# Two float16 bit patterns per edge instead of three small integers in a counting sort on TensorE

## The chip, the cores and the metric

The kernel runs on one core of a Trainium2 chip, in one launch. The metric is device time in microseconds (us), the median of several runs. In the profile PE is TensorE (PEld its weight loads), DVE is VectorE, ACT is ScalarE, POOL is GpSimd and SP the engine that issues most of the DMAs; each runs its own list of instructions in order and meets the others at semaphores.

## The reference

Two graph layers over 100,000 nodes and 25,000 edges, all rows 128 float32 wide. The edges come sorted by destination.

```python
# layer 0: per relation r (16 of them) the mean of x[src] over the edges of type r into a node
out = einsum('nri,rio->no', mean_by(dst, type)(x[src]), W_rel) + x @ W_root + bias
x1  = layernorm(x + relu(out))
# layer 1: messages along the edges, summed at dst, then an update of every node
h        = relu(concat(x1[src], x1[dst], edge_attr) @ msg_W1 + msg_b1)
messages = h @ msg_W2 + msg_b2
agg      = segment_sum(messages, dst)
u        = relu(concat(x1, agg) @ upd_W1 + upd_b1) @ upd_W2 + upd_b2
x2       = layernorm(x1 + layernorm(x1 + u) * gamma + beta)
```

## The kernel before

The nodes are worked in 98 units of 1024 rows (128 partitions, 8 rows each), the edges as rows of tiles of 128. Edges are first put in order of their type, in 216 chunks of 128 slots (27,648 slots, some of them empty), since a chunk of one type needs one weight matrix. The products of a chunk are stored in slot order (`ya_d`), and a two-pass counting sort on the chip brings the slots back into order of the destination: pass 1 sorts by the low 8 bits of the destination, pass 2 by the rest. The program runs in these stages:

- Preparation to about 95 us: constants, the slot of each edge by its type, histograms.
- Phase 0: 49 units of layer 0 without the edges' sums (load 512 KB of `x`, 8 transposes on PE, root product, layer norm on DVE, two stores of 512 KB), while POOL scatters the edge records to their slots.
- Loop 1 (27 batches of 8 chunks) and loop 2 (25 batches): in each iteration one batch of the sort, one step of four chunks of the edge products, and one unit of the nodes, woven together (`phase1` of each engine).
- A short chain of sums that links the sorted edges to segments, then phase 2 (the nodes of layer 1 with the edges of layer 0) and phase 3 (the edges of layer 1).

One batch of the sort goes so. DVE copies the batch's numbers out of the staging tile (`kst`, line 1448: key and three values for 8 chunks) and compares the key with a row 0, 1, 2, ... in float16: that gives 8 one-hots `oh` (line 1456). PE multiplies them with triangular matrices into running counts, four matmuls a chunk (`rank_chunk`), and ACT reads each edge's rank out of the product (line 1080). One iteration later DVE splits the ranks into row and column (`place`, lines 1463 to 1468), and builds for every chunk the one-hot of the row, times a value, 128 wide (`ohlo`, line 1477, once per value that is moved), and the one-hot of the column, 196 wide (`ohhi`, line 1479). PE's `move_chunk` multiplies them, one matmul per value, and so adds each value to its place in a PSUM table. The numbers are small integers that float16 holds: an edge carries three (the low part of slot and destination, the high part of both, the top of the slot). Between the passes DVE takes the next key out of the table, and after pass 2 it puts slot and destination together again.

The order of the work in an iteration is written out by hand. On DVE: stage the relation numbers (`wsel`, which lets SP load the next four weight matrices) and `kst`; `oh`; the reciprocal of the last unit's deviations (`d_rs`, line 1375); `place`; moves of chunks 0 and 1; the sum of the unit; moves 2 and 3; the unit's normalisation; moves 4 to 7; its statistics. On PE: rank of chunk 0, transposes of the gathered rows (`xs`), rank 1, the product with the relation's weights, move 0, rank 2, moves 1 and 2, rank 3, move 3, then the first half of the next unit's transposes (`dx`), rank 4, move 4, the second half, rank 5, move 5, the root product in two halves between ranks 6 and 7 and moves 6 and 7. On SP: four weight loads, the load of the next unit's `dx`, two stores of the finished unit, the store of the last step's products to `ya_d`. On POOL: four gathers of `edge_attr` into `ya` (each pair of buffers is free when its `ya_d` store has landed), four gathers of `x` into `xs`.

On ACT the square root `d_sd`, on which `d_rs` waits, stands behind the last chunk's rank of the iteration before:

```python
            def phase1(b, i, u, width, batches, chunks0):
                d_deviation(u.back(1))
                ...
                for t in range(8):
                    rank_chunk(b, t, width, batches, chunks0)
```

Of the kernel before, what the change touches and what calls it, by code (L numbers as in the profile page):

```python
# [13 lines left out]
P = 128  # L14
# [42 lines left out]
def build(nc, A, out):  # L57
# [20 lines left out]
    with ctx:  # L78
        here = [ctx]

        def sb(name, shape, dt=F32):
            return here[0].enter_context(nc.sbuf_tensor(name, shape, dt))
# [94 lines left out]
        w_f = sb("w_f", [P, 3, HT])  # L177
        k1 = sb("k1", [P, 4, HT])
        k2 = sb("k2", [P, 4, 8 * Q2])

# [32 lines left out]
        with ExitStack() as sorting:  # L213
            here[0] = sorting
            ya = [sb(f"ya{i}", [P, 4, YA]) for i in range(2)]
            oh = [sb(f"oh{i}", [P, 8, HIGH], F16) for i in range(2)]
            kst = [sb(f"kst{i}", [P, 4, 8]) for i in range(2)]
            rank = [sb(f"rank{i}", [P, 8]) for i in range(2)]
            rank_i = sb("rank_i", [P, 8], I32)
            lohi_i = sb("lohi_i", [P, 2, 8], I32)  # L220
            lohi = sb("lohi", [P, 2, 8])
            with ExitStack() as here[0]:
                wide_a = sb("wide_a", [P, R * EC])
                wide_b = sb("wide_b", [P, R * HT])
            with ExitStack() as here[0]:
                parts = [sb(f"part{i}", [P, EC, a], F16) for i, a in enumerate((16, 16, TOP, 16))]
                flat_h = [sb(f"flat_h{i}", [TOP, a * 16]) for i, a in enumerate((16, TOP))]
            here[0] = sorting
            ohhi = [sb(f"ohhi{i}", [P, 4, EC], F16) for i in range(2)]
            ohlo = [sb(f"ohlo{i}", [P, 4, 3 * P], F16) for i in range(2)]  # L230
            xs = [sb(f"xs{i}", [P, 4, D]) for i in range(2)]
            xsT = sb("xsT", [P, 4 * P])
            wt = [sb(f"wt{i}", [P, 4, D]) for i in range(2)]
# [347 lines left out]
        def _(pool):  # L581
# [117 lines left out]
        def _(pe):  # L699
# [117 lines left out]
            def move_chunk(b, t, batches, chunks0):  # L817
# [6 lines left out]
                put(perm_ps[0][:, 0:EC], low[:, 0:P], high)  # L824
                more(perm_ps[0][:, EC:2 * EC], low[:, P:2 * P], high)
                put(perm_ps[1][:, 0:EC], low[:, 2 * P:3 * P], high).then_inc(r_moved, 1)

# [399 lines left out]
        def _(dve):  # L1227
# [67 lines left out]

            cp(w_i[:, 0, :], slot_i[:, 0, :])
            ts(w_i[:, 1, :], slot_i[:, 0, :], 3, None, ALU.logical_shift_right)
            link(ts(w_i[:, 2, :], slot_i[:, 0, :], 5, None, ALU.logical_shift_right))
            ts(slot_i[:, 0, :], w_i[:, 0, :], 7, None, ALU.bitwise_and)
            link(ts(slot_i[:, 1, :], w_i[:, 1, :], 3, None, ALU.bitwise_and))  # L1300
            ts(slot_f[:, 0, :], slot_i[:, 0, :], 256.0, None, ALU.mult)
            ts(slot_f[:, 1, :], slot_i[:, 1, :], 512.0, None, ALU.mult)
            link(cp(slot_f[:, 2, :], w_i[:, 2, :]))

# [109 lines left out]
            ts(w_i[:, 1, :], w_i[:, 0, :], LOW - 1, None, ALU.bitwise_and)  # L1414
            ts(w_i[:, 2, :], w_i[:, 0, :], 8, None, ALU.logical_shift_right)
            link(ts(w_f[:, 0, :], trec[:, :, 1], 0.0, None, ALU.is_gt))
            link(cp(w_f[:, 1, :], w_i[:, 1, :]))
            stt(out=k1[:, 0, :], in0=w_f[:, 1, :], scalar=1.0, in1=w_f[:, 0, :], op0=ALU.add, op1=ALU.mult)
            tt(k1[:, 1, :], w_f[:, 1, :], slot_f[:, 0, :], ALU.add)
            link(cp(w_f[:, 2, :], w_i[:, 2, :]))  # L1420
            link(tt(k1[:, 2, :], w_f[:, 2, :], slot_f[:, 1, :], ALU.add))
            ts(k1[:, 0, :], k1[:, 0, :], -1.0, None, ALU.add)
            tt(k1[:, 1, :], k1[:, 1, :], w_f[:, 0, :], ALU.mult)
            tt(k1[:, 2, :], k1[:, 2, :], w_f[:, 0, :], ALU.mult)
            link(tt(k1[:, 3, :], slot_f[:, 2, :], w_f[:, 0, :], ALU.mult))

# [43 lines left out]
            def moves(b, some, batches, b0):  # L1470
# [42 lines left out]
            dve.wait_ge(r_moved, 8 * (Q1 + Q2))  # L1513
            cp(s_f[:, 0:2, :], perm_ps[0][:, 0:2 * EC].rearrange("p (q c) -> p q c", q=2))
            link(cp(s_f[:, 2, :], perm_ps[1][:, 0:EC]))
            link(cp(s_i[:, 0:2, :], s_f[:, 0:2, :]))
            ts(s_i[:, 2, :], s_i[:, 0, :], 8, None, ALU.logical_shift_right)
            link(ts(s_i[:, 3, :], s_i[:, 1, :], 9, None, ALU.logical_shift_right))
            link(cp(s_g[:, 0:2, :], s_i[:, 2:4, :]))
            ts(s_i[:, 2, :], s_i[:, 0, :], LOW - 1, None, ALU.bitwise_and)  # L1520
            link(ts(s_i[:, 3, :], s_i[:, 1, :], 511, None, ALU.bitwise_and))
            cp(s_g[:, 2:4, :], s_i[:, 2:4, :])
            link(stt(out=s_f[:, 0, :], in0=s_g[:, 1, :], scalar=8.0, in1=s_g[:, 0, :], op0=ALU.mult, op1=ALU.add))
            link(stt(out=s_f[:, 1, :], in0=s_f[:, 2, :], scalar=32.0, in1=s_f[:, 0, :], op0=ALU.mult, op1=ALU.add))
# [355 lines left out]
```

## Time and profile before

| what | value |
|---|---|
| median of 3 runs | 2822.36 us (2818.17 to 2825.91) |
| the profiled execution | 2819.54 us |
| its span, first to last instruction | 2817.8 us |
| mean granted clock of TensorE | 0.939 |
| busy: PE, DVE, ACT, POOL | 2307.7, 2434.6, 1564.6, 1691.7 us |
| most instructions' group on DVE by time | `ohlo`, line 1477: 327.9 us in 1248 |

The busy shares are means over stages with different limits, so a stage is read by itself: the busy time of each engine in it against its length, then the waits of the engine with the least idle time, then what the others wait for. In a timeline a bracket at the end of a row says how long the engine had been idle before that instruction and what released it.

### The profile page before, as it was taken

Reading aid. Unit: us, or ns where it says so; the run is one execution under the profiler, and the core shown is the slowest. Engines: PE = TensorE matmul, PEld = TensorE weight load, DVE = VectorE, ACT = ScalarE, POOL = GpSimd, SP = SyncE. Lnnn points to the kernel's source line nnn. Section 1 sums busy time; section 2 is a strip of 40 time slices with the busy share of each in tenths; the row PEclk is TensorE's granted clock in tenths of the full one; section 3 lists DMA queues with packets and bytes.
Section 4 is the critical chain, followed back from the end, with each engine's and each line's share of the span. In section 5 each row is a group of like instructions: output and inputs, shape, how many; then the busy total and the mean of one; then the engine's idle time right before and its main releaser. Section 6 shows DMA issues by size and latency. Waiting matters only on the chain. (4 is left out here: it accounts for less than half of the span.)

```text
span 2817.8 us, 66935 instructions
## 1 busy us (share of the span) xinstructions
PE 2307.7 (82%) x15087; PEld 1765.8 (63%) x15087; DVE 2434.6 (86%) x10654; ACT 1564.6 (56%) x5159; POOL 1691.7 (60%) x1641
## 2 busy tenths in 40 slices
PE   0677776887777888875899999999999969999997
PEld 0555555665555555553777777777777757777775
DVE  7588887999999899998899999999999967877876
ACT  0122222444443444442788888888888845555555
POOL 4777303555555555555466666666666657777775
PEclk9877787989998999997999999999999989999999
DMA  0266664545555555556466666666666545555553
GB/s 28 96 233 229 238 238 159 189 169 176 189 170 184 182 168 176 171 171 123 139 209 205 209 209 207 217 201 216 202 219 208 191 139 147 147 145 145 146 141 81
DMA packets 336731, 494.00 MB, mean 175 GB/s; under 512 B 52893, under 2 KB 248470, under 8 KB 336654
## 3 DMA queue, kind: packets, MB, share of 16 engines
q1 hardware_dynamic: 282062, 391.88, 42.4%
q0 software_dynamic: 54592, 101.31, 13.6%
q14 instruction: 55, 0.45, 0.1%
q8 instruction: 22, 0.36, 0.0%
HBM read 262.65 MB, written 235.32 MB: 177 GB/s over the span
## 5 line engine op out<-in xcount | busy, mean ns | idle before, releaser
L1080 ACT ACTIVATE junk<-bank,neg_off 128x256 bf16<-128x256 f32 (+1 forms) x416 | 219.1, 527 | 341.4 <-PE bank L704 337.3
L615 POOL DMA_INDIRECT ya<-in_edge_attr,trec x216 | 206.1, 954 | 319.0 <-DMA ya_d<-ya 268.4
L615 POOL DMA_INDIRECT xs<-in_x,trec x216 | 272.2, 1260 | 190.5 <-DMA trec<-trec_d 125.0
L701 PE MATMUL bank<-ident,dx 128*128 128x128 f32 x1568 | 257.8, 303 | 115.1 <-DMA dx<-in_x 66.0
L1477 DVE TENSOR_SCALAR ohlo<-iota,lohi,kst 128x128 f16<-128x128 f16 x1248 | 327.9, 331 | 3.8
L1033 ACT ACTIVATE dT<-bank 128x512 f32<-128x512 f32 x196 | 117.1, 597 | 362.6 <-PE bank L701 362.5
L1136 ACT ACTIVATE dx<-ds,nm,rs 128x128 f32<-128x128 f32 x784 | 312.1, 483 | 6.2 <-DVE nm L1624 2.1
L618 POOL DMA_INDIRECT x_d<-ax,last_idx x196 | 234.8, 1198 | 92.0 <-issue 71.1
L615 POOL DMA_INDIRECT xd<-in_x,x_idx x196 | 186.2, 950 | 171.5 <-DVE as L1690 120.7
L701 PEld LDWEIGHTS bank<-ident,dx 128*128 128x128 f32 x1568 | 192.8, 154 | 153.6 <-issue 88.2
L704 PE MATMUL bank<-ohhi,ohlo 128*128 128x196 f16 x1244 | 182.0, 258 | 119.8 <-DVE ohhi L1479 118.6
L618 POOL DMA_INDIRECT trec_d<-rec,t_i x196 | 205.0, 1046 | 100.0 <-issue 62.1
L615 POOL DMA_INDIRECT ya_s<-ya_d,ya_idx x196 | 193.6, 988 | 90.4 <-issue 59.3
L618 POOL DMA_INDIRECT out<-bo,first_idx x196 | 195.8, 999 | 80.7 <-issue 70.2
L704 PE MATMUL bank<-u2c,duT 128*128 128x128 f32 x1568 | 223.3, 285 | 16.0 <-ACT duT L1106 14.9
L615 POOL DMA_INDIRECT bsrc<-x_d,src_idx x196 | 189.7, 968 | 73.9 <-issue 58.6
L704 PEld LDWEIGHTS bank<-ohhi,ohlo 128*128 128x128 f16 x1244 | 104.3, 101 | 189.7 <-DVE ohhi L1479 171.6
L1113 ACT ACTIVATE junk<-bank 128x128 bf16<-128x128 f32 x784 | 205.6, 296 | 25.7 <-DVE dw L1609 25.1
L1384 DVE SCALAR_TENSOR_TENSOR dx<-ds,d_rs,beta 128x128 f32<-128x128 f32 x784 | 214.3, 345 | 4.2
L704 PEld LDWEIGHTS bank<-u2c,duT 128*128 128x128 f32 x1568 | 189.8, 191 | 43.1 <-ACT duT L1106 33.9
L1633 DVE SCALAR_TENSOR_TENSOR ds<-dw,rs,dx 128x128 f32<-128x128 f32 x784 | 211.5, 343 | 0.0
L891 PE MATMUL bank<-dT,u1c 128*128 128x512 f32 x392 | 201.0, 595 | 0.0
(352 smaller groups left out, 6649.6 us busy)
## 6 DMA issues: line engine op xcount, KB each, us to landing
dx<-in_x SPq DMA_DIRECT2D x98, 512.0 KB
x_d<-dx SPq DMA_DIRECT2D x98, 512.0 KB, 2.8
x_nodes<-dx SPq DMA_DIRECT2D x98, 512.0 KB, 3.8
dx<-x_nodes SPq DMA_DIRECT2D x98, 512.0 KB
out<-dx SPq DMA_DIRECT2D x98, 512.0 KB
ya_d<-ya SPq DMA_DIRECT2D x54, 520.0 KB, 4.7
wt<-in_L_gnn_W_rel SPq DMA_DIRECT2D x216, 64.0 KB
prev_r<-prev_d SPq DMA_DIRECT2D x98, 128.0 KB
```

The lines of the kernel that those rows point to most:

```text
L615: pool.indirect_dma_start(dst, None, table, bass.IndirectOffsetOnAxis(at, 0)).then_inc(s, 16)
L618: pool.indirect_dma_start(table, bass.IndirectOffsetOnAxis(at, 0), src, None, bounds_check=last, oob_is_err=False).then_inc(s, 16)
L701: return pe.transpose(ps, rows_, ident[0:n, 0:n])
L704: return pe.matmul(ps, a, b, start=False, stop=False, skip_group_check=True)
L891: pe.matmul(fU_ps[:, :], u1c[:, :], dT[:, h, :], start=True, stop=True).then_inc(f_u_ps, 1)
L1033: return act.activation(dst, src, ACT.Copy)
L1080: act.activation(junk[:, t % 2, 0:width], rank_ps[t % 2][:, 0:width], ACT.Relu, bias=neg_off[:, 0:1], accum_out=rank[b.slot][:, t:t + 1]). ...
L1113: ins = act.activation(junk[:, h, t * D:t * D + D], fV_ps[h][:, t * D:t * D + D], ACT.Square, scale=float(D) ** -0.5, accum_out=stats[:, 4 ...
L1136: ins = act.activation(do[u.slot][:, t, :], dr[u.slot][:, t, :], ACT.Identity, bias=nm3[:, t:t + 1], scale=rs[:, 8 + t:9 + t])
L1384: ins = stt(out=dx1[u.slot][:, t, :], in0=ds[u.slot][:, t, :], scalar=d_rs[:, t:t + 1], in1=beta[:, :], op0=ALU.mult, op1=ALU.add)
L1477: ts(ohlo[t // 4][:, t % 4, q * P:q * P + P], iota16[:, 0:P], lohi[:, 0, t:t + 1], kst[b.slot][:, 1 + q, t:t + 1], ALU.is_equal, ALU.mult)
L1633: ins = stt(out=dr[u.slot][:, t, :], in0=dw[:, t, :], scalar=rs[:, t:t + 1], in1=dx1[u.quarter][:, t, :], op0=ALU.mult, op1=ALU.add)
```

## The change

Each edge now carries two numbers. The first is a float16 whose low 15 bits are slot + 1024 and whose sign bit is bit 0 of the destination (to which 256 is added, as before); the second holds that sum's bits from bit 2 on, plus 1024, with bit 1 as its sign. With 1024 added neither pattern is a subnormal number, and the largest exponents stay below infinity. DVE puts the patterns together with integer operations and reads them as float16 (`halves` takes the lower half of every 32-bit word); the multiplication with the one-hots and the sum in PSUM keep them exactly. So `ohlo` has two parts instead of three, `kst` three rows instead of four, `move_chunk` two matmuls instead of three, and the taking apart after each pass is written anew. The preparation of the slot's parts (8 instructions) becomes one addition; POOL zeroes two rows of `s_i`, since only the lower halves are written later, and less of `k2`.

```diff
+        def halves(a):
+            return a.bitcast(F16).rearrange("p (c k) -> p c k", k=2)[:, :, 0]
...
-            pool.memset(k2[:, 1:4, :], 0.0)
+            pool.memset(k2[:, 1:3, :], 0.0)
+            pool.memset(s_i[:, 0:2, :], 0)
...
                 put(perm_ps[0][:, 0:EC], low[:, 0:P], high)
-                more(perm_ps[0][:, EC:2 * EC], low[:, P:2 * P], high)
-                put(perm_ps[1][:, 0:EC], low[:, 2 * P:3 * P], high).then_inc(r_moved, 1)
+                more(perm_ps[0][:, EC:2 * EC], low[:, P:2 * P], high).then_inc(r_moved, 1)
...
-            cp(w_i[:, 0, :], slot_i[:, 0, :])
-            ts(w_i[:, 1, :], slot_i[:, 0, :], 3, None, ALU.logical_shift_right)
-            link(ts(w_i[:, 2, :], slot_i[:, 0, :], 5, None, ALU.logical_shift_right))
-            ts(slot_i[:, 0, :], w_i[:, 0, :], 7, None, ALU.bitwise_and)
-            link(ts(slot_i[:, 1, :], w_i[:, 1, :], 3, None, ALU.bitwise_and))
-            ts(slot_f[:, 0, :], slot_i[:, 0, :], 256.0, None, ALU.mult)
-            ts(slot_f[:, 1, :], slot_i[:, 1, :], 512.0, None, ALU.mult)
-            link(cp(slot_f[:, 2, :], w_i[:, 2, :]))
+            link(ts(slot_i[:, 1, :], slot_i[:, 0, :], CODE, None, ALU.add))
...
-            ts(w_i[:, 2, :], w_i[:, 0, :], 8, None, ALU.logical_shift_right)
+            ts(w_i[:, 2, :], w_i[:, 0, :], 1, 15, ALU.bitwise_and, ALU.logical_shift_left)
...
+            link(tt(w_i[:, 2, :], w_i[:, 2, :], slot_i[:, 1, :], ALU.bitwise_or))
             ts(k1[:, 0, :], k1[:, 0, :], -1.0, None, ALU.add)
+            tt(k1[:, 1, :], halves(w_i[:, 2, :]), w_f[:, 0, :], ALU.mult)
+            link(ts(w_i[:, 1, :], w_i[:, 0, :], 2, None, ALU.logical_shift_right))
...
                     after(dve, r_moved, b.n * 8 + t - 7 + 8 * b0)
-                    for q in range(3):
+                    for q in range(2):
                         ts(ohlo[t // 4][:, t % 4, q * P:q * P + P], iota16[:, 0:P], lohi[:, 0, t:t + 1],
                            kst[b.slot][:, 1 + q, t:t + 1], ALU.is_equal, ALU.mult)
...
             dve.wait_ge(r_moved, 8 * Q1)
-            cp(k2[:, 1:3, 0:EC], perm_ps[0][:, 0:2 * EC].rearrange("p (q c) -> p q c", q=2))
-            link(cp(k2[:, 3, 0:EC], perm_ps[1][:, 0:EC]))
+            cp(halves(s_i[:, 0, :]), perm_ps[0][:, EC:2 * EC])
+            link(cp(k2[:, 1:3, 0:EC], perm_ps[0][:, 0:2 * EC].rearrange("p (q c) -> p q c", q=2)))
             dve.sem_inc(r_first, 1)
-            link(cp(s_i[:, 0, :], k2[:, 2, 0:EC]))
-            link(ts(s_i[:, 1, :], s_i[:, 0, :], 511, None, ALU.bitwise_and))
-            link(ts(k2[:, 0, 0:EC], s_i[:, 1, :], -1.0, None, ALU.add))
+            link(ts(s_i[:, 2, :], s_i[:, 0, :], 0x7FFF, 6, ALU.bitwise_and, ALU.logical_shift_right))
+            link(ts(k2[:, 0, 0:EC], s_i[:, 2, :], float(-CODE // 64 - 1), None, ALU.add))
...
             dve.wait_ge(r_moved, 8 * (Q1 + Q2))
-            cp(s_f[:, 0:2, :], perm_ps[0][:, 0:2 * EC].rearrange("p (q c) -> p q c", q=2))
...
+            for q in range(2):
+                ins = cp(halves(s_i[:, q, :]), perm_ps[0][:, q * EC:q * EC + EC])
...
```

On DVE, the first moves of a batch in loop 1, before the change (`lohi` holds row and column of the ranks, `ds` is the unit's sum):

```order
L1468 CAST lohi<-lohi_i 128x16
L1477 TENSOR_SCALAR ohlo<-iota,lohi,kst 128x128 x3
L1479 TENSOR_SCALAR ohhi<-iota,lohi 128x196
L1477 TENSOR_SCALAR ohlo<-iota,lohi,kst 128x128 x3
L1479 TENSOR_SCALAR ohhi<-iota,lohi 128x196
L1348 SCALAR_TENSOR_TENSOR ds<-bank,dx 128x512 x2
```

The same place of DVE's list after the change:

```order
L1467 CAST lohi<-lohi_i 128x16
L1476 TENSOR_SCALAR ohlo<-iota,lohi,kst 128x128 x2
L1478 TENSOR_SCALAR ohhi<-iota,lohi 128x196
L1476 TENSOR_SCALAR ohlo<-iota,lohi,kst 128x128 x2
L1478 TENSOR_SCALAR ohhi<-iota,lohi 128x196
L1346 SCALAR_TENSOR_TENSOR ds<-bank,dx 128x512 x2
```

Each chunk's run of three `ohlo` is a run of two; nothing else moved.

On PE, from the first half of a unit's transposes (`ident,dx`) over the rank (`oh`) and move (`ohhi,ohlo`) of chunk 4 to the second half, in loop 1 before the change:

```order
L701 MATMUL bank<-ident,dx 128x128 x4
L704 MATMUL bank<-oh,rank_a 128x256
L704 MATMUL bank<-oh,rank_b 128x256
L704 MATMUL bank<-oh,rank_c 128x256
L704 MATMUL bank<-oh,ones 128x256
L704 MATMUL bank<-ohhi,ohlo 128x196 x3
L701 MATMUL bank<-ident,dx 128x128 x4
```

The same place of PE's list after it:

```order
L707 MATMUL bank<-ident,dx 128x128 x4
L710 MATMUL bank<-oh,rank_a 128x256
L710 MATMUL bank<-oh,rank_b 128x256
L710 MATMUL bank<-oh,rank_c 128x256
L710 MATMUL bank<-oh,ones 128x256
L710 MATMUL bank<-ohhi,ohlo 128x196 x2
L707 MATMUL bank<-ident,dx 128x128 x4
```

The move has two matmuls instead of three; the transposes and ranks stand in the same places.

## Rows read from the trace of the kernel before

**Rows 1.** Busy time by stretch: phase 0, loop 1, loop 2 (columns named).

```profile
core 0: us, PE busy (x) PEld busy (x) DVE busy (x) ACT busy (x) POOL busy (x), PEclk, DMA share, GB/s
95.00:447.00 352.00, 265.66 (x1692) 203.68 (x1691) 290.80 (x1337) 74.08 (x149) 171.14 (x176) 0.78 0.61 218
447.00:904.00 457.00, 358.02 (x2571) 272.17 (x2571) 417.19 (x2025) 181.87 (x572) 248.49 (x223) 0.90 0.53 177
...
915.00:1308.00 393.00, 316.14 (x2203) 215.92 (x2204) 363.03 (x1714) 181.11 (x503) 216.33 (x196) 0.98 0.55 168
```

**Rows 2.** Groups of the page: busy us, mean ns, idle before and releaser.

```profile
L1477 DVE TENSOR_SCALAR ohlo<-iota,lohi,kst 128x128 f16<-128x128 f16 x1248 | 327.9, 331 | 3.8
...
L704 PE MATMUL bank<-ohhi,ohlo 128*128 128x196 f16 x1244 | 182.0, 258 | 119.8 <-DVE ohhi L1479 118.6
```

**Rows 3.** DVE in order of time, loop 1: start, length, what, idle before.

```profile
645.68 0.18 DVE L1448 COPY kst<-k 128x32 f32 x1
...
647.56 0.20 DVE L1375 RECIPROCAL d_rs<-d_sd 128x8 f32<-128x8 f32 x1
...
658.09 0.75 DVE L1477 TENSOR_SCALAR ohlo<-iota,lohi,kst 128x128 f16<-128x128 f16 x3
658.76 0.26 DVE L1479 TENSOR_SCALAR ohhi<-iota,lohi 128x196 f16<-128x196 f16 x1
...
661.86 0.18 DVE L1448 COPY kst<-k 128x32 f32 x1 [0.16 <-issue]
...
664.59 0.20 DVE L1375 RECIPROCAL d_rs<-d_sd 128x8 f32<-128x8 f32 x1 [0.76 <-issue]
```

**Rows 4.** PE in order of time: move 4, next unit's transposes, move 4 again.

```profile
639.98 0.43 PE L704 MATMUL bank<-ohhi,ohlo 128*128 128x196 f16 x3 [0.64 <-DVE ohhi L1479]
...
655.18 1.11 PE L701 MATMUL bank<-ident,dx 128*128 128x128 f32 x4 [0.98 <-DMA dx<-in_x]
...
656.94 0.70 PE L704 MATMUL bank<-ohhi,ohlo 128*128 128x196 f16 x3
```

**Rows 5.** ACT in order of time: the read of chunk 7's rank, two iterations.

```profile
645.43 0.19 ACT L1080 ACTIVATION_READ_ACCUMULATOR junk<-bank,neg_off 128x1 f32 x1
...
664.18 0.19 ACT L1080 ACTIVATION_READ_ACCUMULATOR junk<-bank,neg_off 128x1 f32 x1
```

**Rows 6.** SP in order of time: the load of the next unit.

```profile
650.55 0.34 SPq L426 DMA_DIRECT2D dx<-in_x  x1
```

**Rows 7.** POOL in order of time: first gather of `ya`, a late one of `xs`.

```profile
662.12 0.94 POOL L615 DMA_INDIRECT ya<-in_edge_attr,trec  x1 [4.49 <-DMA ya_d<-ya]
...
670.87 2.33 POOL L615 DMA_INDIRECT xs<-in_x,trec  x1 [0.30 <-issue]
```

**Rows 8.** Waits in loop 1: us in total, times, longest.

```profile
DVE d_rs L1375 <- ACT d_sd L1047: 15.7, 7, 12.8
```

**Rows 9.** DVE in order of time, ends of loop 1 and loop 2.

```profile
904.60 0.57 DVE L1503 COPY k<-bank 128x392 f32<-128x392 f32 x1 [1.81 <-PE bank L704]
...
1290.93 0.17 DVE L1463 CAST rank_i<-rank 128x8 int32<-128x8 f32 x1 [3.71 <-ACT junk L1080]
```

**Rows 10.** POOL in order of time, last iterations of loop 2.

```profile
1266.76 0.94 POOL L615 DMA_INDIRECT ya<-in_edge_attr,trec  x1 [5.50 <-DMA ya_d<-ya]
```

**Rows 11.** PE in order of time, same place.

```profile
1280.87 0.66 PE L701 MATMUL bank<-ident,xs 128*128 128x128 f32 x4 [3.14 <-DMA xs<-in_x,trec]
```

**Rows 12.** DVE in order of time: slot preparation, then the taking apart after pass 2.

```profile
72.10 0.27 DVE L1296 COPY w_i<-slot_i 128x216 int32<-128x216 int32 x1
...
74.03 0.32 DVE L1305 CAST ones<-ones 128x128 f16<-128x128 f32 x1
...
1308.36 0.57 DVE L1514 COPY s_f<-bank 128x392 f32<-128x392 f32 x1 [0.44 <-PE bank L704]
...
1313.87 3.42 DVE L1533 TENSOR_TENSOR types_s<-s_f,cap 128x3136 f32<-128x3136 f32 x1
```

**Rows 13.** Phase 0 in order of time: a load of `dx` and its first use.

```profile
428.33 0.47 SPq L426 DMA_DIRECT2D dx<-in_x  x1
...
433.09 0.42 PEld L701 LDWEIGHTS bank<-ident,dx 128*128 128x128 f32 x4 [0.23 <-DMA dx<-in_x]
```

More of the change, by code:

```diff
@@ L19 @@
 LOW = 256
+CODE = 1024
 OFF = 32768.0
@@ L177, in build @@
         w_f = sb("w_f", [P, 3, HT])
-        k1 = sb("k1", [P, 4, HT])
-        k2 = sb("k2", [P, 4, 8 * Q2])
+        k1 = sb("k1", [P, 3, HT])
+        k2 = sb("k2", [P, 3, 8 * Q2])
         dx = [sb(f"dx{i}", [P, 8, D]) for i in range(2)]
@@ L216, in build @@
             oh = [sb(f"oh{i}", [P, 8, HIGH], F16) for i in range(2)]
-            kst = [sb(f"kst{i}", [P, 4, 8]) for i in range(2)]
+            kst = [sb(f"kst{i}", [P, 3, 8]) for i in range(2)]
             rank = [sb(f"rank{i}", [P, 8]) for i in range(2)]
@@ L229, in build @@
             ohhi = [sb(f"ohhi{i}", [P, 4, EC], F16) for i in range(2)]
-            ohlo = [sb(f"ohlo{i}", [P, 4, 3 * P], F16) for i in range(2)]
+            ohlo = [sb(f"ohlo{i}", [P, 4, 2 * P], F16) for i in range(2)]
             xs = [sb(f"xs{i}", [P, 4, D]) for i in range(2)]
@@ L1418, in _ @@
             stt(out=k1[:, 0, :], in0=w_f[:, 1, :], scalar=1.0, in1=w_f[:, 0, :], op0=ALU.add, op1=ALU.mult)
-            tt(k1[:, 1, :], w_f[:, 1, :], slot_f[:, 0, :], ALU.add)
-            link(cp(w_f[:, 2, :], w_i[:, 2, :]))
-            link(tt(k1[:, 2, :], w_f[:, 2, :], slot_f[:, 1, :], ALU.add))
+            link(tt(w_i[:, 2, :], w_i[:, 2, :], slot_i[:, 1, :], ALU.bitwise_or))
             ts(k1[:, 0, :], k1[:, 0, :], -1.0, None, ALU.add)
-            tt(k1[:, 1, :], k1[:, 1, :], w_f[:, 0, :], ALU.mult)
-            tt(k1[:, 2, :], k1[:, 2, :], w_f[:, 0, :], ALU.mult)
-            link(tt(k1[:, 3, :], slot_f[:, 2, :], w_f[:, 0, :], ALU.mult))
+            tt(k1[:, 1, :], halves(w_i[:, 2, :]), w_f[:, 0, :], ALU.mult)
+            link(ts(w_i[:, 1, :], w_i[:, 0, :], 2, None, ALU.logical_shift_right))
+            link(ts(w_i[:, 0, :], w_i[:, 0, :], 2, 14, ALU.bitwise_and, ALU.logical_shift_left))
+            link(ts(w_i[:, 1, :], w_i[:, 1, :], CODE, None, ALU.add))
+            link(tt(w_i[:, 2, :], w_i[:, 0, :], w_i[:, 1, :], ALU.bitwise_or))
+            link(tt(k1[:, 2, :], halves(w_i[:, 2, :]), w_f[:, 0, :], ALU.mult))
             def stage_types(i):
@@ L1513, in _ @@
             dve.wait_ge(r_moved, 8 * (Q1 + Q2))
-            cp(s_f[:, 0:2, :], perm_ps[0][:, 0:2 * EC].rearrange("p (q c) -> p q c", q=2))
[L1515 to L1524, printed above, removed]
+            for q in range(2):
+                ins = cp(halves(s_i[:, q, :]), perm_ps[0][:, q * EC:q * EC + EC])
+            link(ins)
+            link(ts(s_i[:, 2:4, :], s_i[:, 0:2, :], 0x7FFF, None, ALU.bitwise_and))
+            link(ts(s_i[:, 0:2, :], s_i[:, 0:2, :], 15, None, ALU.logical_shift_right))
+            link(cp(s_g[:, :, :], s_i[:, :, :]))
+            link(ts(s_f[:, 1, :], s_g[:, 2, :], float(-CODE), 0.0, ALU.add, ALU.max))
             cp(ya_idx[:, :], s_f[:, 1, :])
+            link(stt(out=s_f[:, 0, :], in0=s_g[:, 1, :], scalar=2.0, in1=s_g[:, 0, :], op0=ALU.mult, op1=ALU.add))
+            link(stt(out=s_f[:, 0, :], in0=s_g[:, 3, :], scalar=4.0, in1=s_f[:, 0, :], op0=ALU.mult, op1=ALU.add))
             ts(s_g[:, 0, :], s_g[:, 3, :], 0.0, None, ALU.is_gt)
-            link(stt(out=s_f[:, 0, :], in0=s_g[:, 3, :], scalar=float(LOW), in1=s_g[:, 2, :], op0=ALU.mult, op1=ALU.add))
-            link(ts(s_f[:, 0, :], s_f[:, 0, :], float(1 - LOW), None, ALU.add))
+            link(ts(s_f[:, 0, :], s_f[:, 0, :], float(1 - LOW - 4 * CODE), None, ALU.add))
             link(tt(key_f[:, 0, :], s_f[:, 0, :], s_g[:, 0, :], ALU.mult))
```

4 lines of the change are left out of this document (2 added, 2 removed).

## The prediction

> **What bounds the kernel now.** I read the busy time by stretch first. In loop 1 DVE is busy 417.19 of 457 us and in loop 2 363.03 of 393 (91% and 92%); PE has 78% and 80%, POOL 54% and 55%, and the DMA engines 0.53 and 0.55 of their time [rows 1]. So in both loops, where nearly all that changes lies, the question is what ends DVE's few waits. The groups come next: the instructions of line 1477 are DVE's largest, 1248 of them, and have almost no idle time ahead of them (3.8 us in all), while PE's moves wait 118.6 us for DVE [rows 2]. DVE sets the pace, PE follows it.
>
> Then one iteration in order of time, from one copy of `kst` to the next: 645.68 to 661.86, 16.18 us [rows 3]. In it DVE is once late for something: `d_rs` at 664.59 waited 0.76 us. It stands 1.88 us behind `kst` where nothing holds it (647.56). The waits of loop 1 name what it waits for, ACT's `d_sd`: seven times, 15.7 us, of which 12.8 are one wait of the loop's start [rows 8]. In ACT's list that instruction stands behind chunk 7's rank. So there is a second chain beside DVE's, and it is only just shorter. It goes from the iteration's start over SP's four weight loads to the issue of `dx`, 4.87 us behind `kst` (650.55) [rows 6]; the load lands and PE begins its transposes at 9.50 (655.18, after 0.98 us of waiting for that DMA); move 4 follows at 11.26 (656.94) [rows 4], and ACT has read chunk 7's rank at 18.69 (664.18 plus 0.19) [rows 5]. DVE wants it at 16.18 + 1.88 = 18.06. In the iteration before, move 4 at 639.98 waited for DVE, not for the load [rows 4], and from there to the end of the rank's read (645.62) it took 5.64 us, against 7.43 here [rows 4, 5]: the same matmuls at the two levels of TensorE's clock, whose mean in loop 1 is 0.90 and in loop 2 0.98 [rows 1].
>
> **The change, part by part.** *One `ohlo` fewer a chunk.* Three of them take 658.76 - 658.09 = 0.67 us from start to start [rows 3], 0.223 us each; the mean of 331 ns in the group [rows 2] overlaps with the next one's start. Loop 1 has 27 batches, loop 2 has 25, so 52 x 8 = 416 go: 92.9 us, 1.79 an iteration. If DVE alone decided, that would all be gained.
>
> This is where a page of the Trainium skill would give another number. The row says 0.223 us for 128 float16 elements. "VectorE: DVE Perf Modes", section "The TRN2 errata — SBUF-src ops pay a fixed extra latency per instruction", puts an SBUF operation at 58 cycles of 0.96 GHz plus the elements over the mode's factor; with its factor 4 for 16-bit tensor_scalar that is an estimate of 94 ns, and the sum by it would be 39 us. The rows, in which the pitch is measured with nothing waited for, disagree, and I go by them.
>
> *One move matmul fewer a chunk.* PE is not what DVE waits for except over the chain above. There three moves (4 to 6) lie between the load and chunk 7's rank; at 258 ns each, overlapped [rows 2], I take 0.1 us a matmul, 0.3 off the chain.
>
> *What is late next.* An iteration of 16.18 - 1.79 = 14.39 us wants chunk 7's rank at 14.39 + 1.88 = 16.27 behind its own `kst`. The load of `dx` hangs on the iteration's start and doesn't come earlier. With it at 9.50, the late one of rows 4, the first transposes and rank 4 take 1.76 us there at the low clock, some 1.2 at the full one (an estimate between half and all of it). At the full clock the rank is read at 9.50 + 1.2 + 5.64 - 0.3 = 16.04: no wait, with 0.23 to spare. At the low clock it is 9.50 + 1.76 + 7.43 - 0.4 = 18.29, which is 2.02 too late. A wait of DVE at `d_rs` lengthens that iteration, but not the next load's way, so the iteration after has that much more time: two neighbouring waits add up to the 2.02, about 1.0 an iteration where the clock stays low. Loop 1's mean of 0.90 is a fifth of its time at the low level: 27 x 0.2 x 1.0 = 5 us lost. Bounds: nothing lost, or all 27 at 1.0, 27 us. Loop 2, with 0.98, I leave at nothing; its bound is 21 iterations with a unit, another 21 us.
>
> POOL gets less air as well: `ya` at 662.12 waited 4.49 us for the store, and the last `xs` gather ends near 673.20 [rows 7]. The stores sit behind the normalisation, which four removed instructions (0.89 us) bring forward, so POOL's wait shrinks by 1.79 - 0.89 = 0.9, to 3.6. That hides it; the new `xs` come 0.9 later against PE's next iteration, at a place where PE then waits for `dx` anyway.
>
> *Where the pace isn't DVE's.* At loop 1's end DVE waits 1.81 us for PE [rows 9], which there works off the last unit behind its `dx`: of that batch's 1.79 us I count 0.4, so 1.4 are lost. In loop 2's last iterations no unit is left, DVE's iterations get short and the gathers decide: after its wait for a store at 1266.76 [rows 10] POOL goes from gather to gather, PE waits 3.14 us for `xs` at 1280.87 [rows 11], and DVE 3.71 for a rank at 1290.93 [rows 9]. Everything up to that store comes earlier; of the four and a half batches behind it, two and a half (4.5 us) and half of another (0.8) gain nothing: 5.3 lost.
>
> *Around the loops.* The slot's preparation, 72.10 to 74.03, 1.93 us [rows 12], becomes one instruction of about 0.32 (that of the 17 between 1308.36 and 1313.87, 5.51 us [rows 12]); PE, SP and the first unit wait for what DVE does behind it, so 1.6 come off. After pass 2 there are 13 instructions for 17, with ten links for eleven: 0.9 off. Between the passes four for five: 0.3 off. Ahead of loop 1 there are 14 for 13 and three links more: 0.6 on (bounds 0.3 and 1.3, all four at 0.32). Five of the new instructions read or write every second float16, a form that no row shows: I take them like their neighbours, with twice that (1.6 us more) and nothing (1.6 less) as bounds. POOL's memset of `s_i` comes long before anyone reads it; I cost it at nothing.
>
> The sum on the profiled execution: its 2819.54 us is its span of 2817.8 and 1.7 around it. 2819.5 - 92.9 + 5.0 + 1.4 + 5.3 - 1.6 - 0.9 - 0.3 + 0.6 = 2736.1. The median of the runs is 2.8 above the profiled one, so 2739; 2738 is written down.
>
> **Rivals.** *A, the chain behind `dx` decides (0.22).* The clock stays at the lower level through loop 1: 22 us more than I count, 2760; with loop 2 as well, 2781. For it: the waits are there already [rows 8], and the slack is 0.23 us. Against it: one in twelve of PE's 2571 matmuls in loop 1 goes [rows 1], but the iteration shrinks by a ninth, so PE's busy share rises. "TensorE: Matmul & The Clock Gate" of the Trainium skill, "HAM oscillation — how this bites in real kernels", says that waits on DMA between bursts put the array back to its slow clock, and each burst then begins there; loop 1, where PE waited for `dx` ahead of its slow stretch, agrees, and by that rule a shorter iteration with an unmoved load would give A its 2760.
>
> *B, the gathers decide (0.05).* If `xs` lands 2 us later than the time that PE can spare, half of that returns in each of some 46 iterations by the same alternation: 46 us less gain, 2784; one us late, 2761. For it: the tail shows the gathers as a bound [rows 10, 11]; against it: 4.49 us of POOL's waiting.
>
> *C, what is removed frees less than its pitch (0.03).* The instructions behind it would have to need time that the third `ohlo` now covers; at half the pitch 46 us of gain go and the time is 2784. Nothing in the rows speaks for it: runs of DVE instructions stand without a gap [rows 3]. By the page on VectorE named above it would be 2792.
>
> *D, slower (0.05).* The DMAs come closer together and `dx` lands later. The iteration is no shorter than before once DVE's two neighbouring waits add up to 2 x 1.79 us, that is with the rank at 19.85 and the transposes at 19.85 - 6.54 = 13.3 behind `kst`: a load of 8.4 us instead of the 4.6 between 650.55 and 655.18. Each us beyond costs half of it 46 times, 23 us; at 10 us the kernel takes 2859. Against it: phase 0 moves 218 GB/s with its DMA engines 0.61 busy [rows 1], and there a load still took 4.76 us from issue to use [rows 13]; the loops would reach about 177 x 16.18 / 14.39 = 199.
>
> **How the numbers follow.** My forecast has 0.65, with its own range from 2727 (nothing lost in loop 1's waits, and 6 us for runs that differ) to 2750 (half of loop 1 at the low clock, 8 us more, and 4 for the runs). A has 0.22, B 0.05, C 0.03, D 0.05. From 2724 to 2768 the range holds my case and the nearer half of A and B, eight in ten. About 0.3%, 8 us, is what a measurement of this kernel can tell from no change. A, B and C are all faster by more: faster 0.95; D gives 0.04 to slower, and the stretch of it near its threshold 0.01 to no change.
>
> **What would show it.** In the changed profile `ohlo` has 832 instructions and about 110 us less busy time by its group, the moves on PE 832 matmuls; `kst` follows `kst` after 14.4 us in most of loop 1 and a little more in loop 2, where `oh` is wider; phases 2 and 3 keep their length. Waits of `d_rs` for `d_sd` above 10 us in loop 1 beyond its start, or any in loop 2's middle, speak for A; PE waiting for `xs` in the loops' middle and DVE behind it for B; a pitch of `ohlo` that isn't 0.22 for C; transposes later than 11 us behind `kst` for D. The forecast is wrong if the iteration stays above 15.5 us or if the time lies outside the range.

## The result, and the profile after

| | before | after |
|---|---|---|
| median of the runs, us | 2820.44 (4 runs) | 2751.47 (4 runs) |
| ratio, 95% interval | | 0.9755 [0.9736, 0.9773] |
| profiled execution, its span, us | 2819.54, 2817.8 | 2749.65, 2747.9 |
| first `kst` of loop 1, us | 446.7 | 444.5 |
| loop 1 up to loop 2's first `kst`, us | 460.2 | 419.0 |
| loop 2's first two iterations, us | 29.6 | 30.8 |
| its next 18, us | 298.0 | 269.1 |
| its last five, up to `types_s`, us | 79.4 | 74.3 |
| `types_s` to the span's end, us | 1503.9 | 1510.2 |

The changed kernel is 69 us faster by the medians and 69.9 by the profiled executions. The prediction said 2738 for the median, 13 below what came, and 83.4 for the profiled gain. So the time lies in the stated range of 2724 to 2768, but 1.5 us above the 2727 to 2750 that the prediction gave its own case, and some 14 us of the expected gain are missing. A second profiled execution of the changed kernel (c0, below) gives 72.2 against a second one of before (b0).

The page of the changed kernel, with the lines that answer to those shown of before:

```profile
span 2747.9 us, 65677 instructions
PE 2259.6 (82%) x14671; PEld 1729.4 (63%) x14671; DVE 2337.5 (85%) x10227; ACT 1562.6 (57%) x5159; POOL 1663.3 (61%) x1642
...
L707 PE MATMUL bank<-ident,dx 128*128 128x128 f32 x1568 | 257.7, 303 | 147.8 <-DMA dx<-in_x 98.4
...
L1476 DVE TENSOR_SCALAR ohlo<-iota,lohi,kst 128x128 f16<-128x128 f16 x832 | 231.6, 331 | 3.8
...
L710 PE MATMUL bank<-ohhi,ohlo 128*128 128x196 f16 x830 | 141.8, 256 | 67.1 <-DVE ohhi L1478 66.4
```

`ohlo` has 832 instructions of the same 331 ns, where [rows 2] had 1248; the group's busy time fell by 96.3 us, not by the 110 that were predicted. PE's moves wait 66.4 us for DVE instead of 118.6. What has grown is PE's wait for `dx`, over the whole kernel from 66.0 to 98.4 us on that line.

The busy times by stretch (loop 1; the first two iterations of loop 2; its next 18):

```profile
core 0: us, PE busy (x) PEld busy (x) DVE busy (x) ACT busy (x) POOL busy (x), PEclk, DMA share, GB/s
445.00:863.00 418.00, 322.66 (x2358) 246.59 (x2358) 369.78 (x1812) 180.81 (x572) 238.82 (x223) 0.92 0.58 193
863.00:894.00 31.00, 25.81 (x148) 17.00 (x149) 21.73 (x105) 14.06 (x39) 15.61 (x15) 0.89 0.55 183
894.00:1163.00 269.00, 227.71 (x1545) 155.08 (x1544) 248.58 (x1186) 135.98 (x377) 156.67 (x144) 0.98 0.58 193
```

DVE is busy 88% of loop 1, where [rows 1] had 91%: it waits more than before. Two neighbouring iterations of loop 1 on DVE show for what:

```profile
655.40 0.18 DVE L1447 COPY kst<-k 128x24 f32 x1
...
657.28 0.20 DVE L1373 RECIPROCAL d_rs<-d_sd 128x8 f32<-128x8 f32 x1
...
658.13 0.54 DVE L1476 TENSOR_SCALAR ohlo<-iota,lohi,kst 128x128 f16<-128x128 f16 x2
658.58 0.27 DVE L1478 TENSOR_SCALAR ohhi<-iota,lohi 128x196 f16<-128x196 f16 x1
...
669.42 0.18 DVE L1447 COPY kst<-k 128x24 f32 x1 [0.16 <-issue]
...
672.70 0.20 DVE L1373 RECIPROCAL d_rs<-d_sd 128x8 f32<-128x8 f32 x1 [1.32 <-ACT d_sd L1052]
```

The first takes 14.02 us; iterations without a wait take some 14.0 and 14.6 in turn, where 14.39 was forecast. The next one waits 1.32 us at `d_rs`, takes 16.09 to the following `kst` and so gains next to nothing. Two `ohlo` take 658.58 - 658.13 = 0.45 from start to start, 0.225 each beside the 0.223 of [rows 3]. SP, PE and ACT in the first of them:

```profile
660.28 0.34 SPq L431 DMA_DIRECT2D dx<-in_x  x1
...
664.34 0.65 PE L707 MATMUL bank<-ident,dx 128*128 128x128 f32 x4 [2.02 <-DMA dx<-in_x]
...
665.75 1.12 PE L707 MATMUL bank<-ident,dx 128*128 128x128 f32 x4
...
672.29 0.19 ACT L1085 ACTIVATION_READ_ACCUMULATOR junk<-bank,neg_off 128x1 f32 x1
672.38 0.29 ACT L1052 ACTIVATE d_sd<-d_mv,eps 128x8 f32<-128x8 f32 x1
```

`dx` is issued 4.88 us behind `kst` and used at 8.94, both as in [rows 4, 6] and earlier if anything. But PE now waits 2.02 us for it instead of 0.98. Its first four transposes still take 0.65 us, the next four 1.12, at the lower of the clock's two levels (2.4 and 1.2 GHz); and chunk 7's rank is read at 16.89 plus 0.19, where DVE wanted it at 14.02 + 1.88 = 15.90. That is 17.08 us, between the 16.04 and 18.29 that the prediction gave for the full and the low clock. This is the second chain of the prediction. What it costs in all, loops 1 and 2 without the start:

```profile
PE bank L710 <- DVE ohhi L1478: 66.4, 68, 1.7
PE bank L707 <- DMA dx<-in_x: 53.0, 40, 2.7
...
DVE d_rs L1373 <- ACT d_sd L1052: 21.8, 11, 8.4
DVE rank_i L1462 <- ACT junk L1085: 12.2, 3, 5.6
```

The same waits for `dx` and `d_sd` before the change:

```profile
PE bank L701 <- DMA dx<-in_x: 19.3, 28, 1.5
...
DVE d_rs L1375 <- ACT d_sd L1047: 8.1, 7, 5.2
```

The columns are the sum, the number and the longest in us. Of the 21.8 us at `d_rs`, 6.4 lie in loop 1's middle, 3.2 at its end, 8.4 at loop 2's start (before: 5.2) and 3.9 in loop 2's middle, where there were none.

### The profile page after: what moved, and what is told of

Read it like the earlier page. It is cut to its first block and busy times, and to the rows that moved or that the text cites. A ratio compares the mean times of both kernels' runs of the same rounds, so it can differ in the third digit from the quotient of the medians.

```text
span 2747.9 us, 65677 instructions
## 1 busy us (share of the span) xinstructions
PE 2259.6 (82%) x14671; PEld 1729.4 (63%) x14671; DVE 2337.5 (85%) x10227; ACT 1562.6 (57%) x5159; POOL 1663.3 (61%) x1642
## 5 line engine op out<-in xcount | busy, mean ns | idle before, releaser
L707 PE MATMUL bank<-ident,dx 128*128 128x128 f32 x1568 | 257.7, 303 | 147.8 <-DMA dx<-in_x 98.4
L621 POOL DMA_INDIRECT xs<-in_x,trec x216 | 253.9, 1175 | 183.4 <-DMA trec<-trec_d 117.8
L624 POOL DMA_INDIRECT x_d<-ax,last_idx x196 | 223.0, 1138 | 94.1 <-issue 77.0
L624 POOL DMA_INDIRECT out<-bo,first_idx x196 | 195.8, 999 | 80.4 <-issue 69.9
L710 PE MATMUL bank<-u2c,duT 128*128 128x128 f32 x1568 | 225.3, 287 | 16.8 <-ACT duT L1111 14.6
L1476 DVE TENSOR_SCALAR ohlo<-iota,lohi,kst 128x128 f16<-128x128 f16 x832 | 231.6, 331 | 3.8
L1118 ACT ACTIVATE junk<-bank 128x128 bf16<-128x128 f32 x784 | 205.7, 296 | 29.6 <-DVE dw L1604 29.4
L710 PE MATMUL bank<-ohhi,ohlo 128*128 128x196 f16 x830 | 141.8, 256 | 67.1 <-DVE ohhi L1478 66.4
L710 PE MATMUL bank<-w_root,dT 128*128 128x128 f32 x1176 | 191.4, 307 | 0.0
```

The costliest lines, as they stand in the source:

```text
L621: pool.indirect_dma_start(dst, None, table, bass.IndirectOffsetOnAxis(at, 0)).then_inc(s, 16)
L624: pool.indirect_dma_start(table, bass.IndirectOffsetOnAxis(at, 0), src, None, bounds_check=last, oob_is_err=False).then_inc(s, 16)
L707: return pe.transpose(ps, rows_, ident[0:n, 0:n])
L710: return pe.matmul(ps, a, b, start=False, stop=False, skip_group_check=True)
L1118: ins = act.activation(junk[:, h, t * D:t * D + D], fV_ps[h][:, t * D:t * D + D], ACT.Square, scale=float(D) ** -0.5, accum_out=stats[:, 4 ...
```

## The experiments

My theory after the comparison: DVE's list sets the pace, an `ohlo` is worth its pitch, and the missing gain sits in the chain behind `dx`. Rivals: the gain is PE's, which lost a third of its moves; the waits come from the low clock, `dx` or not; the missing part is chance, or lies in phases 2 and 3. Kernels that were timed together share their runs of before, whose median was 2826.99 us beside c0, e1, e2 and e4, 2824.61 beside b0, e5, e6 and e7, and 2819.82 beside e8, e9 and e10; medians from different groups compare to some 7 us.

**c0, the changed kernel again, and b0, before again.**

> The changed kernel once more, for what one execution differs from the next. It took 2751.5 us; its phases 2 and 3 together came out 6 us longer than those of the kernel before, from the copies of inv_last to the end, though no instruction of theirs is changed. If that is chance of one execution, this one's phase 2 (DVE's dw of its fifth iteration to bxT's first) differs from the first profile's by some us and the whole stays within 2748 to 2756. If it belongs to the changed kernel, phase 2 is again 5 to 6 us longer than before's 884.

> The kernel before once more, for its phases 2 and 3: between DVE's dw of the fifth iteration and bxT's first, its first profile took 887.9 us, while the changed kernel and three relatives of it took 892.0 to 894.4. If that belongs to the kernels, this one is again within 1 us of 888; if it is chance, anywhere from 888 to 894.

c0 took 2748.51 us, ratio 0.9725 [0.9697, 0.9752]. Its profiled execution has a span of 2754.8 with more waits in the sorting loops:

```profile
DVE d_rs L1373 <- ACT d_sd L1052: 28.1, 16, 8.1
```

b0 (2828.67 us, one run, no interval) has 458.4, 32.1, 299.0, 80.1 and 1509.0 us in the rows of the table above from loop 1 on, c0 has 426.8, 30.5, 270.2, 76.3 and 1509.1. Phase 2, from `dw` of its fifth iteration to the first `bx1T`, took 887.9 us in the first execution of before, 891.6 in b0, and 889.8 to 895.2 in the eleven other profiled executions told of here; b0's begins with this row:

```profile
1394.26 0.69 DVE L1609 TENSOR_TENSOR dw<-bank,gamma 128x512 f32<-128x512 f32 x1
```

So the 6 us that the change seemed to lose behind the sort need not be the change's: the first execution of before had the shortest phase 2 of all, and in the second pair the times behind the sort are 1509.0 and 1509.1. What remains is in the loops: loop 1 gained 41.2 us in the first pair and 31.6 in the second, loop 2's first two iterations -1.2 and 1.6, its next 18 28.9 and 28.8.

**e7, the old addresses.** Every tile at its size of before, the last parts unused:

```
-        slot_i = sb("slot_i", [P, 2, HT], I32)
+        slot_i = sb("slot_i", [P, 3, HT], I32)
...
-            ohlo = [sb(f"ohlo{i}", [P, 4, 2 * P], F16) for i in range(2)]
+            ohlo = [sb(f"ohlo{i}", [P, 4, 3 * P], F16) for i in range(2)]
```

> The changed kernel with its tiles at the sizes of before (slot_i, slot_f, k1, k2, kst and ohlo keep their unused last part), so that every tile behind them has its old address in SBUF. If addresses make phase 2 of the changed kernel 4 to 6 us longer, this one's is 888 again and the whole 2743 to 2747; if not, 892 to 894 and 2747 to 2754.

2753.84 us, ratio 0.9744 [0.9715, 0.9773], phase 2 889.8: neither number that was asked for, and the time is that of the changed kernel. Nothing here speaks for the addresses, and with b0 I take the difference for chance.

**e1 and e2, each half put back alone.** e1 writes a third `ohlo` a chunk on DVE that nobody reads, e2 does a third move on PE with what DVE has written:

```
...
+                    ts(ohlo[t // 4][:, t % 4, 2 * P:3 * P], iota16[:, 0:P], lohi[:, 0, t:t + 1],
+                       kst[b.slot][:, 1, t:t + 1], ALU.is_equal, ALU.mult)
```
```
-                more(perm_ps[0][:, EC:2 * EC], low[:, P:2 * P], high).then_inc(r_moved, 1)
+                more(perm_ps[0][:, EC:2 * EC], low[:, P:2 * P], high)
+                put(perm_ps[1][:, 0:EC], low[:, P:2 * P], high).then_inc(r_moved, 1)
```

> The changed kernel with a third ohlo per chunk on DVE again, into a place that nobody reads; PE still does two moves. Theory (DVE's list sets the pace, each ohlo is worth its pitch of 0.223 us): the sorting iterations go back to about 16.1 us and nearly the whole gain goes, 2810 to 2824 us. Rival (the gain came from PE: one move less a chunk, and a clock that is raised more of the time): most of the gain stays, 2751 to 2770.

> The changed kernel with a third move matmul per chunk on PE again (the second value's ohlo once more, into the second bank of perm_ps, which nobody reads); DVE still writes two ohlo. Theory: PE does it while it waits for DVE anyway; only three moves lie on the chain behind dx, 0.1 us each, and the waits at d_rs grow by a few tenths in the iterations that have one: 2751 to 2758 us. Rival (PE's work sets the pace): most of the gain goes, over 2790. A third way: a busier PE keeps its higher clock more of the time and the waits shrink: 2744 to 2751.

e1 took 2825.13 us, 0.9991 [0.9977, 1.0005] of before: with DVE's third instruction the whole gain is gone, a little more than expected. e2 took 2750.25, 0.9729 [0.9697, 0.976], not to be told from c0. The group of e1's added line, from 470 us on:

```profile
L1478 DVE TENSOR_SCALAR ohlo<-iota,lohi,kst 128x128 f16<-128x128 f16 x413 | 140.4, 340 | 0.0
```

No idle time ahead of it. The gain is DVE's; PE's third move cost nothing that shows.

**e4, `dx` earlier.** SP loads the unit after next at the place where it loaded the next; one load more stands ahead of loop 1:

```
             def phase1(i, u):
                 load_types(i.back(-1))
-                load_nodes(u.back(-1))
+                load_nodes(u.back(-2))
...
             load_types(At(0, 0))
+            load_nodes(At(0, N0 + 1))
```

> The changed kernel with dx loaded one unit further ahead in the two sorting loops: at its place in SP's list, behind the four weight loads, stands the load of the unit after next; one more load ahead of loop 1. Theory (what DVE still waits for at d_rs beyond the start is the chain SP weights, dx, transposes, moves 4 to 7, rank 7): PE no longer waits for dx in the loops (56 us before), the waits of d_rs fall from 34.8 us to those of the loops' starts, 13 to 20, and the time to 2734 to 2743 us. Rival (the low clock alone makes PE late, dx or not): the waits stay above 28 and the time within 2747 to 2755. Second rival (the load now runs beside the stores and the gathers and makes them late): PE waits for xs instead, 2755 or more.

2722.86 us, 0.9634 [0.9606, 0.9662]: 25.6 below c0, timed beside it, and faster than both kernels of this case. The gain is larger than I expected. The middles of the two loops:

```profile
474.00:818.00 344.00, 259.01 (x2063) 197.89 (x2060) 322.13 (x1582) 158.88 (x504) 204.82 (x192) 1.00 0.61 201
873.00:1137.00 264.00, 220.83 (x1546) 151.85 (x1545) 247.58 (x1187) 136.03 (x378) 152.40 (x145) 1.00 0.60 195
```

The granted clock is 1.00 in both, 0.95 and 0.98 in the same stretches of the changed kernel's first execution, 0.92 and 0.97 in c0's. DVE's waits from loop 1's start to the end of the sort, and two iterations of DVE:

```profile
DVE d_rs L1374 <- ACT d_sd L1053: 12.7, 3, 7.8
...
660.74 0.18 DVE L1448 COPY kst<-k 128x24 f32 x1 [0.16 <-issue]
662.62 0.20 DVE L1374 RECIPROCAL d_rs<-d_sd 128x8 f32<-128x8 f32 x1
...
675.21 0.18 DVE L1448 COPY kst<-k 128x24 f32 x1 [0.15 <-issue]
677.08 0.20 DVE L1374 RECIPROCAL d_rs<-d_sd 128x8 f32<-128x8 f32 x1
```

Three waits are left, at the starts of the loops and at loop 1's end (7.8, 3.5 and 1.4 us); in no iteration between them does `d_rs` wait. Loop 1 takes 402.8 us, loop 2's first two iterations 26.0, the next 18 264.2: 16.2, 4.8 and 4.9 us less than in the changed kernel's first execution, 24.0, 4.5 and 6.0 less than in c0. My expectation had left the starts as they were; 5 to 6 us of the gain come from the first, where `d_rs` waited 13.0 and 14.1 us.

"TensorE: Matmul & The Clock Gate" of the Trainium skill, "HAM oscillation — how this bites in real kernels", would have a loop that waits on its DMAs begin each burst slow. e4's 1.00 without the waits agrees with it. But the waits of the page's example are of 3 to 5 us and every burst behind them is slow; in the middle of the changed kernel's loop 1 PE waits for `dx` 22 times, at most 2.0 us, and the clock is 0.95 all the same. Nor are waits on DMAs the whole of it here, as e10 below shows.

**e6, `dx` later.** The same load behind the two stores of the finished unit (`dx1` in the code, `dx` in the rows):

```
-                load_nodes(u.back(-1))
                 keep_nodes(u.back(1))
+                load_nodes(u.back(-1))
```

> The changed kernel with the load of dx one place later in SP's list, behind the two stores of dx1, which wait for DVE's normalisation (9 us behind kst). Theory: dx is issued at 9.7 instead of 4.9 and lands at 14 to 19, PE's rank 7 is read 6.6 to 9 behind that, 4.3 to 11.5 us after DVE wants it; and since the normalisation stands behind d_rs in DVE's list, a wait moves the next load with it, so that neighbouring iterations don't share it as they do now but each pays it whole: an iteration of 18.7 to 26 us, 2950 to 3280 us, the middle near 3035. Rival (DVE's waits at d_rs don't come from dx): under 2800. A third way (the wait is shared by two neighbours after all): 2850 to 3015.

3130.44 us, 1.1091 [1.1063, 1.1118]: in the range, above its middle. Two of DVE's iterations, and SP and PE around the load that the second waits for:

```profile
838.56 0.18 DVE L1447 COPY kst<-k 128x24 f32 x1
848.80 0.20 DVE L1373 RECIPROCAL d_rs<-d_sd 128x8 f32<-128x8 f32 x1 [8.28 <-ACT d_sd L1052]
...
861.15 0.18 DVE L1447 COPY kst<-k 128x24 f32 x1 [0.16 <-issue]
870.41 0.20 DVE L1373 RECIPROCAL d_rs<-d_sd 128x8 f32<-128x8 f32 x1 [7.30 <-ACT d_sd L1052]
...
856.09 0.36 SPq L441 DMA_DIRECT2D x_d<-dx  x1
856.56 0.36 SPq L441 DMA_DIRECT2D x_nodes<-dx  x1
857.47 0.35 SPq L431 DMA_DIRECT2D dx<-in_x  x1
...
862.46 1.11 PE L707 MATMUL bank<-ident,dx 128*128 128x128 f32 x4 [8.36 <-DMA dx<-in_x]
```

Every iteration waits 7.1 to 9.7 us, more at the loops' starts (15.3 and 10.9), and none is spared. The load hangs on DVE's normalisation, that on `d_rs`, and `d_rs` on the last load: a ring. In the changed kernel the load hangs only on what DVE does ahead of `d_rs`, which is why there an iteration with a wait is followed by one without.

**e8, `dx` ahead of the weights**, but no further ahead:

```
-                load_types(i.back(-1))
                 load_nodes(u.back(-1))
+                load_types(i.back(-1))
```

> The changed kernel with the load of dx ahead of the four weight loads in SP's list instead of behind them; the same unit as before, no further ahead. Theory (what costs is that dx is issued 4.9 us behind kst, behind the loads that wait for this iteration's wsel): dx can now be issued as soon as the store of ya of the iteration before is, some 4 us before kst, and lands before PE wants it at 6.9; no waits at d_rs in the loops' middle, no low clock there, 2720 to 2732 us, like the load further ahead. Rival (it is the second load in flight that helps, not the earlier issue): 2740 or more.

2730.57 us, 0.9685 [0.9668, 0.9702]. The time is in the theory's range, and by the ratios e8 is 11 us better than c0, e4 26: a good part of what e4 wins comes from the earlier issue alone. But the low clock didn't go, as it was said to: it is 0.94, yet `d_rs` waits less than half as long as in the changed kernel at 0.95 (10.2 us instead of 21.8). So the low clock alone does not make these waits. PE now waits for something else. The window is loop 1's middle, the waits are those of loops 1 and 2 without the start:

```profile
475.00:823.00 348.00, 274.30 (x2065) 215.28 (x2064) 322.71 (x1584) 157.87 (x504) 213.60 (x192) 0.94 0.61 199
...
PE bank L707 <- DMA xs<-in_x,trec: 63.1, 36, 3.9
...
DVE d_rs L1373 <- ACT d_sd L1052: 10.2, 9, 4.0
...
611.90 2.92 POOL L621 DMA_INDIRECT xs<-in_x,trec  x1 [0.30 <-issue]
...
616.75 0.61 SPq L431 DMA_DIRECT2D dx<-in_x  x1
```

`dx` is now issued while POOL issues the gathers of `xs` (611.90 to 618.6), and PE's wait for `xs` is 63.1 us where e4 has 14.7. That the load delays the gathers is read from their nearness in time, not tried by itself. It is the prediction's rival B, in a kernel where it wasn't looked for, and by the ratios some 14 us lie between e8 and e4.

**e5, e9 and e10, the early load with three values, with a third move, with a third `ohlo`.** e5 is e4's edit in the kernel before; e9 and e10 are e2's and e1's on top of e4.

> The kernel before, three values, with dx loaded one unit further ahead, the same edit that made the changed kernel 25.6 us faster. Theory (the change's missing gain was lost in waits for dx, and in the low clock that follows them): three values leave DVE's list 1.79 us an iteration longer, which covers most of that chain, so only what the profile shows is won: 7 us of the start's wait, 3 of loop 2's, 3 of the later waits at d_rs, 10 to 15 in all, 2806 to 2814 us; and the step from three values to two is then worth 83 to 91 us with the early load, against 70 to 75 without. Rival (the early load is worth the same in both): 2790 to 2799.

> The early load together with a third move matmul on PE alone. Theory: without waits at d_rs PE's third move is wholly beside DVE's work: within 4 us of the early load's 2722.9. Rival (PE's share of the change is worth something by itself): 2730 or more.

> The early load together with a third ohlo on DVE alone, 416 instructions. Theory (with the chain behind dx out of the way DVE's list alone sets the pace, but for the loops' tails): 416 x 0.223 = 92.9 less the 5.3 of loop 2's tail, where the gathers decide: 2722.9 + 87.6 = 2810, between 2805 and 2814. Rival (a DVE instruction in a row without waits is worth less than its pitch): 2800 or less.

| | `dx` as it was | `dx` one unit earlier |
|---|---|---|
| three values | 1 (before) | 0.9962 [0.9945, 0.9979] (e5, 2812.98 us) |
| two, third `ohlo` on DVE | 0.9991 [0.9977, 1.0005] (e1, 2825.13) | 0.9972 [0.9958, 0.9985] (e10, 2811.41) |
| two, third move on PE | 0.9729 [0.9697, 0.976] (e2, 2750.25) | 0.9667 [0.9649, 0.9685] (e9, 2724.73) |
| two values | 0.9725 [0.9697, 0.9752] (c0, 2748.51) | 0.9634 [0.9606, 0.9662] (e4, 2722.86) |

All three came out as the theory said. The early load is worth 11.6 us with three values and 25.6 with two; the third value is worth 69.0 and 78.5 us with the old load (the first timing, and c0's) and 90.1 with the early one (e5 less e4; 92.6 by the ratios). e10 is 88.5 above e4 and 86.7 above e9, which was timed beside it, where 87.6 was worked out from the pitch and the tail. PE's third move costs 1.7 and 1.9 us by the medians, less than the runs can tell. Most of loop 1 in e10, and PE's longest sum of waits in its loops, which hold none for `dx`:

```profile
470.00:836.00 366.00, 272.97 (x1957) 205.28 (x1956) 345.67 (x1679) 150.08 (x477) 204.34 (x182) 0.92 0.53 178
...
PE bank L711 <- DVE ohhi L1481: 145.2, 121, 1.9
```

The clock is low here too, where PE waits for DVE and not for `dx`. In this stretch DVE waits neither for PE's moves nor at `d_rs`.

## Why the prediction was right, and where it missed

*What bounds the kernel, right.* DVE's list sets the pace; e1, e2, e9 and e10 show it, the last two with the other chain out of the way.

*The 92.9 us for 416 `ohlo`, right.* e10 less e4 is 88.5 for the whole, and the prediction had 5.3 of it lost in the tail. The other end, 39 us by a page's cycle count ("VectorE: DVE Perf Modes" of the Trainium skill, "The TRN2 errata — SBUF-src ops pay a fixed extra latency per instruction"), is far off: 88.5 / 416 is 0.213 us each, not the estimated 94 ns. The same section says that its count falls short of its own measurements, by which the fixed part is about 150 cycles instead of 58; that is an estimate of (150 + 32) / 0.96 GHz = 190 ns, which is nearer.

*PE's matmul, about right.* It counted as 0.3 us of the chain; e2 and e9 can't tell it from nothing.

*The edits around the loops.* Behind pass 2 the instructions ahead of `types_s` took 4.61 us instead of the 5.51 of [rows 12], the 0.9 as predicted:

```profile
1233.07 0.65 DVE L1513 CAST s_i<-bank 128x196 f16<-128x196 f32 x2 [1.68 <-PE bank L710]
...
1237.68 3.42 DVE L1528 TENSOR_TENSOR types_s<-s_f,cap 128x3136 f32<-128x3136 f32 x1
```

The predicted 1.0 ahead of loop 1 can't be seen: loop 1 began between 441.3 and 451.0 us in all the executions.

*The tail, about right.* Its five iterations and the 0.9 were to gain 4.5 us; they gained 5.1 and 3.8.

*Loop 1's 5.0 us lost at `d_rs`, mis-sized.* The mechanism is the one described, and e4 and e6 show it from both sides. By the clock's record in the traces, each of the nine waits of `d_rs` in the middles of the changed kernel's loops, and each of the 13 in c0's, comes 7 to 11 us behind the start of a stretch at 1.2 GHz. The gain of loop 1 was to be 42.1 us (48.2 less 5.0, less 1.4, and 0.3); it was 41.2 in one execution and 31.6 in the next. The term was worked out from a clock that stays as it was, a fifth of the time low. That mean came out near it: 0.92 over loop 1 against 0.90. But how often an iteration draws the slow stretch varies from one execution to the next, and the term is 5.9 us by the first pair and 15.5 by the second; that it came near in the first is chance. The prediction's own signs for rival A were more than 10 us of waits in loop 1 beyond its start, which was not reached in the first execution (6.4, and 3.2 at the end) and was in the second, or any wait in loop 2's middle, which both executions have.

*Loop 2 at nothing, wrong.* It said that loop 2, with its clock of 0.98, loses nothing. Its 18 middle iterations gained 28.9 us instead of 32.2: one in six waits behind a slow stretch, each of the three 1.1 to 1.6 us. And loop 2's start was left out of the sum altogether. Its second iteration waits long at `d_rs`, and that wait grew as DVE's list shrank, from 5.2 to 8.4 us in the first pair and from 7.7 to 8.1 in the second:

```profile
871.48 0.16 DVE L1447 COPY kst<-k 128x24 f32<-128x24 f32 x1
882.04 0.20 DVE L1373 RECIPROCAL d_rs<-d_sd 128x8 f32<-128x8 f32 x1 [8.42 <-ACT d_sd L1052]
```

So of the 3.6 us of these two iterations little was to be had: they came out at -1.2 and 1.6, and with the early load at 0.4 (26.4 in e5, 26.0 in e4). The missing 13.5 us of the first pair are 0.9 in loop 1, 4.8 at loop 2's start, 3.3 in its middle, 6.3 behind the sort (taken for chance of the first execution of before), less 1.2 ahead of the loops and 0.6 in the tail.

*The rivals.* A's mechanism is real and at work, at less than its price of 22 us more. B came only in e8. C, half the pitch, is excluded by e10. D's direction is real when the load is moved (e6), but the change itself did not delay it.

*One reason was wrong.* PE's busy share was said to rise and hold the clock up. In the middle of loop 1 it went from 80% (314.41 of 395 us) to 79% (273.51 of 348).

## What to carry to other kernels

When the busiest engine's list is cut, the gain ends where the next chain begins, so work out that chain's slack before and after, and move its first link (here one load, issued a unit earlier) together with the cut: apart they were worth 78.5 and 11.6 us, together 104. Iterations at a loop's start or end that already wait for something else give little of the cut, and belong in the sum with a line of their own. A load moved earlier has to be looked at beside what it then meets.

## What was not expected of the hardware

Moving one load raised the clock: with `dx` a unit earlier (e4) both loops' middles run at a granted clock of 1.00, against 0.92 to 0.98 in the two executions of the changed kernel, though PE has the same work. Over the whole kernel it is 0.952 to 0.956 in e4's four runs and 0.931 to 0.945 in the eight of the changed kernel. Which waits lower it and which do not stays open: with a third `ohlo` loop 1's middle has no wait for `dx` either and yet 0.92 (e10).

A load behind two stores of 512 KB each on the same queue (e6, 856.09 to 857.47) took longer than one without them: in e6's loop 1 it is 4.84 to 6.17 us from the issue of `dx` to the transposes that wait for it, in 24 loads, against 3.32 to 4.30 in 23 of the changed kernel. That the stores do it, and not what else runs then, is not shown.

Executions differ by several us in a phase that nothing changed: phase 2 took 887.9 and 891.6 us in two executions of the kernel before, and up to 895.2 in the other kernels, so a difference of that size between two profiles says nothing of the change.
